# Attention and expert layer on one core: mask in the decay product, values by TensorE, row and state work moved between engines

**Trace summary.** How to read it: one execution, slowest core, us unless ns; L and a number is a source line. 1 busy time by engine, 2 the same in 40 slices (tenths; PEclk the granted TensorE clock), 3 DMA queues, 4 the chain that set the end, 5 groups by cost and what they waited for, 6 DMA issues and landing times.

```text
span 185.4 us, 4278 instructions
## 1 busy us (share of the span) xinstructions
PE 161.4 (87%) x1555; PEld 120.2 (65%) x1555; DVE 140.0 (76%) x355; ACT 99.1 (53%) x243; POOL 91.0 (49%) x132
## 2 busy tenths in 40 slices
PE   6689799985999988869999967799799978699993
PEld 2356466662867656538678845689699857476681
DVE  5588899996899999999999887967825811364643
ACT  8743964378465554615576469778758742500000
POOL 5455538683146894798797981752314340000000
PEclk9999999999999999969999999999999999999999
DMA  4899870000010000000000900000000000003324
GB/s 128 254 304 327 173 136 8 5 8 2 23 31 16 12 2 9 0 5 4 0 4 0 222 8 0 4 0 0 0 4 0 2 0 4 0 4 113 113 70 156
DMA packets 14100, 9.95 MB, mean 54 GB/s; under 512 B 5480, under 2 KB 14064, under 8 KB 14080
## 3 DMA queue, kind: packets, MB, share of 16 engines
q1 hardware_dynamic: 14048, 9.68, 19.7%
q10 hardware_dynamic: 32, 0.01, 0.0%
HBM read 7.39 MB, written 2.10 MB: 51 GB/s over the span
## 4 chain that ended last, share of the span: by engine, by line
PE 44%; DVE 27%; issue 9%; POOL 6%; ACT 5%; SPq 3%; DMA 2%; ACTq 0%; POOLq 0%; DVEq 0%
PE PS L1091 8%; PE PS L997 6%; PE PS L1079 4%; PE PS L951 4%; POOL SM L473 3%; PE PS L862 3%; DVE NRM L1313 2%; PE PS L826 2%; PE PS L925 2%; PE PS L908 2%; PE PS L1062 2%; DMA X<-in_x 2%; DVE W L1283 2%; DVE VM L1123 2%; DVE SS L1354 2%
## 5 line engine op out<-in xcount | busy, mean ns | idle before, releaser
L473 POOL TENSOR_TENSOR SM<-SM,neghalf 128x16 f32<-128x16 f32 x8 | 23.5, 2937 | 9.4 <-DVE SM L1305 9.4
L951 PE MATMUL PS<-MU,QKT 128*128 128x256 f32 x64 | 15.3, 381 | 0.7 <-ACT QKT L634 0.6
L590 ACT ACTIVATE D<-PS 128x512 f32<-128x512 f32 x16 | 9.4, 596 | 11.6 <-PE PS L828 10.5
L862 PE MATMUL PS<-QKT 32*128 32x128 f32 x256 | 12.1, 305 | 3.8 <-DVE W L1283 2.0
L826 PE MATMUL PS<-late,identb 128*128 128x512 bf16 x30 | 11.7, 389 | 3.5 <-ACT W L590 2.1
L1091 PE MATMUL PS<-QKT,VE 128*128 128x256 f32 x64 | 14.6, 384 | 0.0
L513 POOL TENSOR_SCALAR QKT<-QKT,DR 128x256 f32<-128x256 f32 x16 | 7.5, 478 | 14.2 <-DVE DR L1363 14.1
L862 PEld LDWEIGHTS PS<-QKT 32*128 32x128 f32 x256 | 9.0, 193 | 8.4 <-DVE W L1283 2.9
L590 ACT ACTIVATE W<-PS 128x512 f32<-128x512 f32 x16 | 9.6, 599 | 8.9 <-PE PS L828 8.5
L1091 PEld LDWEIGHTS PS<-QKT,VE 128*128 128x128 f32 x64 | 11.9, 190 | 2.7 <-DVE QKT L1449 1.2
L951 PEld LDWEIGHTS PS<-MU,QKT 128*128 128x128 f32 x64 | 11.8, 190 | 2.6 <-issue 1.1
(11 more groups left out here) (186 smaller groups left out, 444.4 us busy)
## 6 DMA issues: line engine op xcount, KB each, us to landing
X<-in_x SPq DMA_DIRECT2D x8, 256.0 KB, 4.0
C<-in_ctx SPq DMA_DIRECT2D x16, 128.0 KB, 3.6
W<-in_L_ffn_w SPq DMA_DIRECT2D x4, 512.0 KB, 7.0
out<-QKT SPq DMA_DIRECT2D x7, 256.0 KB, 2.1
MROW<-MHL SPq DMA_DIRECT2D x24, 4.0 KB
MU<-in_L_ffn_mu SPq DMA_DIRECT2D x1, 256.0 KB, 5.9
B2R<-in_L_ffn_b SPq DMA_DIRECT2D x16, 16.0 KB, 1.7
out<-QKT SPq DMA_DIRECT2D x2, 128.0 KB, 1.8
```

Of the source, the lines that this page charges most:

```text
L473: pool.tensor_tensor(SM[:, u, 4], SM[:, u, 3], neghalf[:], ALU.pow).then_inc(gn_rs, 1)
L590: act.activation(DEC[b % 2][:, c, half:H:2, :], PS[:, arg_bank(v, half), :].rearrange("p (h i) -> p h i", h=HPC), ACT.Exp).then_inc(dec_sb, 1)
L862: mm = pe.matmul(PS[:, r, hh * P:(hh + 1) * P], QKT[rows, v, DC + hh, :], QKT[rows, v, hh, :], start=True, stop=True)
L951: mm = pe.matmul(PS[:, 1, c * ES:(c + 1) * ES], XNT[:, b % 2, k, c * P:(c + 1) * P], MU[:, k], start=(k == 0), stop=(k == DC - 1))
```

**Timings so far.**

| | us |
|---|---|
| median of 3 executions | 189.72 (186.61 to 190.48) |
| the profiled execution, own time | 187.12 |
| its span in the trace | 185.4 |
| PE busy | 161.4 (87%) |
| DVE busy | 140.0 (76%) |
| ACT busy | 99.1 (53%) |
| POOL busy | 91.0 (49%) |
| chain that ended last: PE, DVE, issue, POOL, ACT | 44%, 27%, 9%, 6%, 5% |

**Task.**

```python
# cross attention with gates; k = v = ctx
itilde, ftilde = gates(concat(q, k, v))            # 8 heads each, q = LN(x)
csum   = cumsum(log_sigmoid(ftilde))
Dtilde = where(tril, csum_i - csum_j, -inf) + itilde_j
D      = exp(Dtilde - rowmax(Dtilde))
C      = (q k^T) * D / sqrt(32)
Htilde = (C v) / max(|sum_j C|, exp(-rowmax))
x      = x + headnorm(Htilde) * gn_w + gn_b
# mixture of 16 experts with 16 slots each
xn     = LN(LN(x)) * gamma + beta
logits = l2(xn) * scale @ l2(mu)
slots  = softmax_over_tokens(logits)^T xn
out    = softmax_over_slots(logits) @ (gelu(slots w1 + b1) w2 + b2)
x      = x + out
```

**Modification.**

- The causal mask stands in contraction rows 64 to 127 of the gate-row product, as an identity in `MROW` and a masked constant in `GROW` (`half_masks`, `indicator_rows`, `fill_rows`). From sequence 2 on an argument is two products of 256 columns and the mask product is gone. There are three row buffers in place of two.
- The centred values are a product of the transposed context with a constant matrix `HHM`, built by `value_matrix`, and a copy from PSUM: by VectorE for sequences 0 and 1, by ScalarE after that. `head_means` and `centre` are gone.
- The state is eight products of 32 columns that write the diagonal blocks alone into a zeroed bank; ScalarE copies it. `blockmask` is gone.
- The factor is spread over partitions by DMA (`FB`); from sequence 1 on GpSimd does the multiply `qf`, and the product `factor` is left for sequence 0 alone.
- `b2` is loaded after all rows; ScalarE preloads one set of functions with exponential and logarithm; some gate products stand elsewhere and one warming product is gone.

```diff
@@ SyncE
+            def factor_rows(b):
+                sp.wait_ge(tok_rows, 3 * (b // GB) + 2)
+                if b >= 3:
+                    sp.wait_ge(qf_sb, b - 1)
+                for k in range(DC):
+                    hk = slice(H * (b % GB) + HPC * k, H * (b % GB) + HPC * k + HPC)
+                    sp.dma_start(FB[:, b % 2, k, :],
+                                 ROWS[hk, b // GB, 3, :].unsqueeze(1).to_broadcast([HPC, HD, P])).then_inc(f_in[b % 2], 16)
...
-                if b >= 2:
-                    sp.wait_ge(arg_ps, 4 * (b - 1))
+                if b >= 3:
+                    sp.wait_ge(arg_ps, 4 * (b - 2))
...
-                    sp.dma_start(GROW[NS:KR, b % 2, k, :], GHL[hk, b // GB]).then_inc(rows_in[b % 2], 16)
+                    for w in range(2):
+                        sp.dma_start(GROW[NS:KR, b % 3, w, k, :], GHL[hk, b // GB]).then_inc(rows_in[b % 3], 16)
+                factor_rows(b)
@@ GpSimd
-            def centre(b):
-                pool.wait_ge(v_mean, b + 1)
-                for c in range(NC):
-                    pool.tensor_tensor(VE[:, NC * b + c, :, 0:HD - 1],
-                                       CX[c][:, b].rearrange("p (h v) -> p h v", h=H)[:, :, 0:HD - 1],
-                                       VM[:, NC * b + c].unsqueeze(2).to_broadcast([P, H, HD - 1]),
-                                       ALU.subtract).then_inc(ve_sb, 1)
+            def half_masks():
+                pool.memset(MSK[:], 0.0).then_inc(msk_step, 1)
...
+                for n, u in enumerate((2, 0, 1)):
+                    for w in range(2):
+                        pool.tensor_copy(GROW[P // 2:P, u, w].rearrange("p k (c j) -> p (k c) j", c=NC),
+                                         MSK[P // 2:P, w].unsqueeze(1).to_broadcast([P // 2, 2 * NC, P])).then_inc(rows_low, 1)
+                        pool.wait_ge(rows_low, 2 * n + w + 1)
+            def qf(b):
+                pool.wait_ge(f_in[b % 2], 16 * DC * ((b + 1) // 2))
+                if b >= 2:
+                    pool.wait_ge(ho_ps, b - 1)
+                pool.tensor_tensor(QF[:, b % 2], QKT[:, NC * b + 1, 0:DC, :], FB[:, b % 2], ALU.mult).then_inc(qf_sb, 1)
...
             recon_weight()
+            half_masks()
             for b in range(NB):
-                if b == 0:
-                    centre(2)
                 pool.wait_ge(s_ps, NC * b + NC)
                 residual(b)
                 if b >= 2:
                     head_rs(b - 2)
                 if b + 2 < NB:
                     ev(b + 2)
+                if b + 1 < NB:
+                    if b == 0:
+                        pool.wait_ge(qf_sb, 1)
+                    qf(b + 1)
                 if b >= 3:
                     lnrs(b - 3)
-                if b < 5:
-                    centre(b + 3)
@@ ScalarE
+            act.preload_act_table_set("natural_log_exp_and_others")
...
+            def kv(b):
+                act.wait_ge(kv_ps, b + 1)
...
+                act.copy(KVS[:, b % 2].rearrange("p k v -> p (k v)"), PS[:, 7, 2 * P:4 * P]).then_inc(kv_sb, 1)
+            def values(b):
+                act.wait_ge(ve_ps, b + 1)
+                act.copy(VE[:, NC * b:NC * b + NC, :, 0:HD - 1].rearrange("p c h v -> p (c h) v"),
+                         PS[:, 5, :].rearrange("p (n v) -> p n v", v=HD)[:, :, 0:HD - 1]).then_inc(ve_sb, 1)
...
             for v in range(NT):
                 b, c = divmod(v, NC)
+                if c == 1 and b + 1 < NB:
+                    kv(b + 1)
                 if v + 2 < NT:
                     decay(v + 2, 0)
+                if c == 1 and b + 2 < NB:
+                    values(b + 2)
@@ TensorE
+            def value_products(b, bank):
+                pe.wait_ge(qk_sb, NC * b + NC)
+                for c in range(NC):
+                    for k in range(DC):
+                        mm = pe.matmul(PS[:, bank, (NC * c + k) * P:(NC * c + k + 1) * P], QKT[:, NC * b + c, DC + k, :],
+                                       HHM[:].rearrange("p r v -> p (r v)"), start=True, stop=True)
...
-                pe.matmul(PS[:, bank, :].rearrange("p (j i) -> p j i", j=HPC), identb[:],
-                          late[:].unsqueeze(1).to_broadcast([P, HPC, P]), start=True, stop=False)
-                pe.matmul(PS[:, bank, :].rearrange("p (j i) -> p j i", j=HPC), GROW[:, b % 2, half, c * P:(c + 1) * P],
-                          MROW[:, b % 2, HPC * half:HPC * half + HPC, c * P:(c + 1) * P],
-                          start=False, stop=True).then_inc(arg_ps, 1)
+                for w in range(2):
+                    mm = pe.matmul(ps[:, :, w * hp:(w + 1) * hp], GROW[:, b % 3, w, half, c * P:(c + 1) * P],
+                                   MR[b % 3][:, hs, c * P + w * hp:c * P + (w + 1) * hp], start=True, stop=True)
+                mm.then_inc(arg_ps, 1)
...
-                    mm = pe.matmul(PS[:, 7, (2 + hh) * P:(3 + hh) * P],
-                              EK[:, b % 2, hh * HPC:(hh + 1) * HPC, :],
-                              VE[:, NC * b, hh * HPC:(hh + 1) * HPC, :].rearrange("p h v -> p (h v)"),
-                              start=True, stop=True)
+                    for r in range(HPC):
+                        x0 = (2 + hh) * P + HD * r
+                        mm = pe.matmul(PS[HD * r:HD * r + HD, 7, x0:x0 + HD], EK[:, b % 2, hh * HPC + r, :],
+                                       VE[:, NC * b, hh * HPC + r, :], start=True, stop=True)
...
+                if c == 1 and b + 2 < NB:
...
+                    value_products(b + 2, 5)
...
                 if b + 1 < NB and c == 0:
                     state(b + 1)
-                    factor(b + 1)
@@ VectorE, loop over the sequences
                 cmul(NC * b)
                 if b == 0:
-                    kv(0)
                     qf(0)
-                    head_means(2)
...
-                if b + 1 < NB:
-                    kv(b + 1)
-                    qf(b + 1)
-                if 1 <= b < 5:
-                    head_means(b + 3)
```

More of the change, by code:

```diff
@@ L95, in xattn_ffn @@
         MROW = sb("MROW", [P, 2, H, SEQ], BF16)
-        GROW = sb("GROW", [P, 2, 2, SEQ], BF16)
+        GROW = sb("GROW", [P, 3, 2, 2, SEQ], BF16)
+        MR = [MROW[:, 0], MROW[:, 1],
+              XNQ[:].rearrange("p u c d -> p (u c d)").bitcast(BF16).rearrange("p (h n) -> p h n", h=H)]
+        MSK = sb("MSK", [P, 2, P])
+        INDX = sb("INDX", [P, HPC, P // 2])
         MHL = sb("MHL", [GH, 2, NS, SEQ], BF16)
@@ L99, in xattn_ffn @@
         IND = sb("IND", [P, HPC])
-        REP = sb("REP", [P, GH, HD])
+        REP = sb("REP", [P, H, HD])
+        FB = sb("FB", [P, 2, DC, P])
+        HHM = sb("HHM", [P, HPC, HD])
         ident = sb("ident", [P, P])
@@ L195, in xattn_ffn @@
         ve_ones = sem("ve_ones")
-        v_sum = sem("v_sum")
-        v_dif = sem("v_dif")
-        v_mean = sem("v_mean")
+        ve_ps = sem("ve_ps")
+        hh_step = sem("hh_step")
+        f_in = [sem("f_in0"), sem("f_in1")]
+        kv_zero = sem("kv_zero")
         rows_one = sem("rows_one")
+        rows_low = sem("rows_low")
+        msk_step = sem("msk_step")
+        indx_sb = sem("indx_sb")
         gn_zero = sem("gn_zero")
@@ L272, in xnb, with row_loads @@
             return XN[:, b] if b < 6 else XNQ[:, b - 6]
+        def row_loads(b):
+            return {0: NS + 2, 1: 2}.get(b, NS + 4) + (row_loads(b - 3) if b >= 3 else 0)
         SOB = [2, 3, 0, 1]
@@ L323, in _ @@
             sp.wait_ge(rows_one, 1)
-            sp.wait_ge(rows_ind, 2)
-            for b in range(NB):
+            sp.wait_ge(rows_ind, 4)
+            for a in range(NS):
+                sp.wait_ge(split, 2 * a + 1)
+                sp.dma_start(MROW[a:a + 1], MHL[0:2 * H, 0, a, :]).then_inc(rows_in[0], 16)
+            sp.wait_ge(split, 2 * NS)
+            for k in range(2):
+                sp.dma_start(GROW[NS:KR, 1, 0, k, :], GHL[H + HPC * k:H + HPC * k + HPC, 0]).then_inc(rows_in[1], 16)
@@ L326, in _ @@
+            for b in range(2, NB):
                 hb = slice(H * (b % GB), H * (b % GB) + H)
-                if b >= 2:
-                    sp.wait_ge(arg_ps, 4 * (b - 1))
+                if b >= 3:
+                    sp.wait_ge(arg_ps, 4 * (b - 2))
                 for a in range(NS):
-                    if b % GB == 0:
-                        sp.wait_ge(split, 2 * NS * (b // GB) + 2 * a + 1)
-                    sp.dma_start(MROW[a:a + 1, b % 2], MHL[hb, b // GB, a, :]).then_inc(rows_in[b % 2], 16)
@@ L333, in _ @@
-                if b == 1 or b == GB:
-                    sp.wait_ge(split, 2 * NS * (b // GB + 1))
-                for k in range(2 if b else 0):
-                    hk = slice(H * (b % GB) + HPC * k, H * (b % GB) + HPC * k + HPC)
-                    sp.dma_start(GROW[NS:KR, b % 2, k, :], GHL[hk, b // GB]).then_inc(rows_in[b % 2], 16)
[L338 to L341, removed]
+                    if b == GB:
+                        sp.wait_ge(split, 2 * NS + 2 * a + 1)
@@ new lines, in _ @@
```

(91 more changed lines are left out.)

83 lines of the change are left out of this document (49 added, 34 removed).

**Forecast.** GpSimd was to bound the loop's second half (about 3.5 us to win) and TensorE 33 to 62 us (about 3.5); with about 1 us each from ramp and loop end, 9 us gained: 181 us, range 175 to 187.5.

**After the run.** Change in run time: +1.8%.

The changed kernel takes 192.81 us (median of 4, 189.53 to 195.66) against 189.05 us for the kernel before (4 runs, 186.61 to 190.48); the ratio is 1.018, 95% interval 1.009 to 1.026. It is slower, by 0.9 to 2.6%; whether by more than 2% the interval leaves open. The profiled execution took 193.42 us with a span of 190.2 us. The ratio leaves two of the four runs out, the profiled one among them, in which the granted clock was lower (0.945 and 0.927 on average) than in the other two (0.973 and 0.982).

A forecast was written before the change was run, and what follows sets the result against it.

The forecast's parts named there:

- So it, and no longer VectorE, sets the second half: Chunk loop: GpSimd, needing about 7.8 us a sequence against today's 9, replaces VectorE as the limit of the second half.
- 3.5 us of gain from the second half of the loop: From 62 to 98 us, GpSimd as the limit leaves about 3.5 us of 36 to win.
- The other 3.5 us: From 33 to 62 us TensorE, 25.6 of 29 us busy, leaves about 3.5 us, function switches inside it.
- some 2.1 us a sequence: Chunk loop: VectorE loses state copy (0.42 us), factor multiply (about the same) and head means (about 1.3 us).
- GpSimd's multiply, put at 0.6 us: Chunk loop: GpSimd gains the factor multiply, 0.6 us a sequence, and loses the subtraction, 1.35 us.
- The ramp: The stretch before the chunk loop was claimed to give about 1 us.
- The way to the other side: Loop: masks and multiply make GpSimd late, VectorE and TensorE wait, 190 us; slower by over 2% had chance 0.06.

**Why the prediction was wrong.**

I had forecast 181 us in a range of 175 to 187.5, and three chances in four for a gain of over 2%. The kernel took 192.81 us, by the ratio 1.8% more than before (0.9 to 2.6%).

**The main cause.** The factor, spread over partitions by two small DMAs a sequence (four source rows, each repeated 32 times), holds up the DMAs issued right after it. Three issues of gate rows (MROW) that took 2.04 us took 5.0 to 5.8, SyncE's queue grew from 3.4 to about 9 us a sequence, and TensorE waited 6.2 us for rows, not 0.3. With the factor back as a TensorE product, its multiply and the state copy back on VectorE, and nothing changed in the rows, the mask or the values, the three issues took 2.0 us again (2.6 once), TensorE waited for no row, and the kernel took 185.89 us, 0.986 of the kernel before where the changed one took 1.018. With everything left as changed and only the source of these DMAs made 128 rows wide, which leaves the factor out of the result, the three issues took 2.1 to 2.6 us, TensorE again waited for no row, and the time was 189.29 us, 1.003 of the kernel before. So the narrow source is shown to be the cause of the late rows and of the slowdown. How the DMA engines come to hold up the next issue is not shown. Without it the kernel is level with the one before and not faster: its start is later by some 3 us, and the second half of the loop gave nothing, as told below.

**The step that failed.** "So it, and no longer VectorE, sets the second half" ("it" is GpSimd): the sum asked which of five computing engines would be the fullest, found GpSimd at 7.8 us a sequence, and took 3.5 us of gain from the second half of the loop. It had no term for the DMA queue, though the diff adds two factor issues and two row issues a sequence to it. The other 3.5 us, put on TensorE in the first half, came in size: from the first score multiply to the seventh it took 21.69 us and not 25.37, 3.7 us less. From the seventh to the last it took 42.96 us and not 39.15, 3.8 us more, as the queue needs 8.9 to 9.6 us a sequence and the rows arrive late from 65 us on, where no computing engine is full. Over the whole loop the gain was 0 and not 7. A term for the queue from issue times measured alone would not have been enough: the added issues are 2.5 us, which makes 5.9 us a sequence, and the kernel with the wide source, at 6.1 us, had no wait for rows. What was missing is the hold-up of about 3 us or more behind the factor.

**The work taken from the engines.** That VectorE would lose some 2.1 us a sequence was right in kind: 17.55 to 14.76 us of 18 from 62 to 80 us. With the queue free, with the factor product, its multiply and the state copy all back on their old engines, the stretch from first to last score multiply fell to 59.65 us, 4.9 less than before. So the rest of the change (the mask in the rows with a third row buffer, the value products, the state in eight products, the single function set, the later load of `b2`) is worth about 5 us together; its parts were not tried one by one.

**Which engine comes next.** I had put GpSimd there. With the factor back it was TensorE, busy 14.61 us of 15. GpSimd's multiply, put at 0.6 us, took 0.76 as a median of seven, and 1.0 as a mean from 62 to 98 us. With the multiply on GpSimd and the queue free (the wide source), GpSimd was busy 14.00 of 15 us from 75 to 90 us and the stretch was 61.14. Its part from the seventh multiply on took 39.44 us, against 39.15 before, so even without the late rows the 3.5 us of the second half did not come. That GpSimd is the reason there is argued from its busy time, not tested.

**The ramp.** I had put it 1 us earlier; in the profile it was 4.7 us later (first score multiply at 38.43 us, not 33.71). In two kernels whose start is the changed one, the one with the factor back on TensorE and the one with the wide source, it was 2.6 and 3.1 us later (36.35 and 36.84). The rest, about 2 us, goes along with the granted clock from 10 to 20 us: 0.55 in the profile of the changed kernel, 0.92 and 1.00 in those two; that it comes from it is not shown. I had counted what the ramp loses (means, function switches) and not what it gets: GpSimd clears a three times larger GROW before the first normalisation (2.66 us, not 0.95), so that this starts at 7.20 and not 5.68 us; the last normalisation starts at 28.27 and not 21.69 us; TensorE has two sets of value products of 1.16 us. Which of them the 2.6 us are made of stays open. With TensorE's old order of the start the first multiply came at 37.29 us, with GpSimd's at 36.03, and with GpSimd's and VectorE's, the factor back as well, at 37.09.

**The way to the other side.** I had named GpSimd, late with masks and multiplies, at 190 us. The time was near by luck; the cause was another. GpSimd's multiply did wait, 4.8 us in all, but for the very DMA that also held up the rows.

**The clock.** In the changed kernel the granted clock was 0.50 from 78 to 80 us and again from 96 to 100 us, after TensorE had stood 2.61 us (until 75.18) and 1.92 us (until 93.57) waiting for rows; from 75 to 90 us it was 0.89 on average and from 90 to 110 us 0.83. With the factor back it was 1.00 in both. At the lower of the two levels, 1.2 GHz, 16 score products that take 0.66 us took 1.17 at 97.5 us. The kernel before shows 0.89 from 75 to 90 us too: 0.55 from 80 to 82 us, after TensorE had stood 2.00 us for VectorE (until 80.29). That the waits brought the clock down is argued from this order; the profile without such waits is consistent with it. How much of the 3.8 us lost in the second half is the clock and how much the waits themselves is not separated.

**What to carry to other kernels.**

When a change moves work from an engine to a DMA, give the issuing queue a row in the sum like any engine: issues a period times their time, against the period. Take that time as measured behind the new DMA, not alone: alone it gave 5.9 us a sequence here, behind the narrow DMA it was about 9. A transfer of 64 KB is not cheap because it is small; one whose source is a few partitions can hold up what is issued behind it, on another queue too. And a stretch that did not change in length can hide a gain and a loss (here 3.7 and 3.8 us), so compare it piece by piece.

**What the hardware showed that I had not expected.**

- An issue of SyncE that takes 0.68 us takes up to 2.39 us behind two factor DMAs, each of 128 pieces of 512 bytes from four partitions, and the delay reaches the other issuing queue: four GROW issues of SyncE took 6.3 us, not 2.7, while ScalarE had issued the factor. From 128 partitions the same bytes delay the next issues hardly or not at all (2.1 to 2.6 us for the three MROW issues, not 2.0). The busy share of the 16 DMA engines was 0.18 meanwhile (56.4 to 60.7 us of the changed kernel), so a low share does not mean a free path.
- Two VectorE instructions of together 0.89 us took 4.04 us beside a GpSimd product of 1.04 us and the memset of 2.66 us behind it.
- TensorE's clock at the start differed between kernels with the same order there: 0.55, 0.92 and 1.00 from 10 to 20 us.
